# Packing the short sixth hidden tile of an expert stage, and moving its down adapter, output product and adapter sum

### What is the reference?

```python
def ffn(x, gate_w, w_up, w_gate, w_down, up_A, up_B, gate_A, gate_B, down_A, down_B):
    topw, sel = top_k(x @ gate_w.T, 2); topw = softmax(topw, axis=1)
    base_up, base_gate = xt @ w_up.T, xt @ w_gate.T                 # T x 704
    for e in range(8):
        c = sum(where(sel == e, topw, 0), axis=1)
        lo_up = 2.0 * (xt @ up_A[e].T @ up_B[e].T)
        lo_gate = 2.0 * (xt @ gate_A[e].T @ gate_B[e].T)
        ch = c[:, None] * (silu(base_up + lo_up) * (base_gate + lo_gate))
        mixed_h += ch
        lora_down += 2.0 * (ch @ down_A[e].T @ down_B[e].T)
    return mixed_h @ w_down.T + lora_down                           # x is added outside
```

### Which lines change?

The 64 real up rows and the 64 real gate rows of the sixth tile are put side by side in one 128-row weight tile, so that one group of matmuls gives both, in one PSUM bank: up in partitions 0 to 63, gate in 64 to 127. For the down adapter and the output product the sixth tile's low half is written into partitions 64 to 127 of the tile that has the high half in 0 to 63, over weights whose 64 rows are loaded twice; two matmuls take the place of three. The elementwise instructions on the sixth tile work on 64 partitions. In TensorE's order the down adapter takes the tile three steps back instead of two, and the output product stands behind step 4's up and gate products instead of ahead of them. The adapter sum moves a step later, and its split into halves becomes the first work of step 4 on ScalarE and VectorE. Their splits of the mixed tile move to the end of the step.

```diff
+FULL = HID // P
+LAST = HID - FULL * P
...
-EXPERT_WEIGHTS = (("au", [KT, P]), ("ag", [KT, P]), ("wu", [KT, HP]), ("wg", [KT, HP]), ("bu", [HP]), ("bg", [HP]),
+EXPERT_WEIGHTS = (("au", [KT, P]), ("ag", [KT, P]), ("wu", [KT, HP]), ("wg", [KT, FULL * P]), ("bu", [HP]), ("bg", [HP]),
...
+        return [((al, slice(0, FULL), al), src[0:FULL * P, :].rearrange("(t p) n -> p t n", p=P)),
+                ((slice(0, LAST), FULL, al), src[FULL * P:HID, :]),
+                ((slice(LAST, 2 * LAST), FULL, al), src[FULL * P:HID, :])]
...
+            "wu": [((al, al, slice(0, HID)), d["w_up"]),
+                    ((al, al, slice(HID, HP)), d["w_gate2"][:, :, FULL * P:HID])],
+             "wg": [((al, al, al), d["w_gate2"][:, :, 0:FULL * P])],
...
+             "bg": [((al, slice(0, FULL * P)), d["gate_b"][:, 0:FULL * P]),
+                    ((al, slice(HID, HP)), d["gate_b"][:, FULL * P:HID])],
...
+        def valid(h):
+            return slice(0, LAST if h % HT == FULL else P)
+        def gate_of(h):
+            h %= HT
+            return ps_g[h % 2][LAST:2 * LAST, :] if h == FULL else ps_g[h % 2][:]
+        def up_of(h):
+            h %= HT
+            return ps_g[h % 2][0:LAST, :] if h == FULL else ps_u[h % 2][:]
+        def low_of(hi, lo, h):
+            return (hi, slice(LAST, 2 * LAST)) if h % HT == FULL else (lo, slice(0, P))
+        def down_passes(pe, out, hi, lo, w_h, w_l, h, start, stop, swap):
+            terms = [(hi, w_h), (hi, w_l)] if h == FULL else [(hi, w_h), (lo, w_h), (hi, w_l)]
+            for m, (x, w) in enumerate(terms):
+                a, b = (x, w) if swap else (w, x)
+                last = pe.matmul(out, a, b, start=start and m == 0, stop=stop and m == len(terms) - 1)
+            return last
...
         @block.tensor
                         for h in range(HT):
-                            three_passes(pe, out, mix_h[:, h, tok], mix_l[:, h, tok],
-                                         wd_h[:, h, :], wd_l[:, h, :], h == 0, False)
+                            down_passes(pe, out, mix_h[:, h, tok], mix_l[:, h, tok],
+                                        wd_h[:, h, :], wd_l[:, h, :], h, h == 0, False, True)
...
             def step(n, h, k):
-                if h == 4 and live(n - 1, NBLK):
-                    if live(n, NBLK):
-                        pe.wait_ge(amf_done, 4 * (n + 1))
-                    output(n - 1, 1 - k)
                 if h == 5 and live(n + 1, NBLK):
                     a_x(n + 1, 1 - k)
                 if live(c, STEPS):
+                    if h == FULL:
+                        at_least(pe, p1_done, c - 1)
+                        for kt in range(KT):
+                            three_passes(pe, ps_g[j][:], wu_h[:, kt, hid], wu_l[:, kt, hid],
+                                         x2h[k][:, kt, :], x2l[k][:, kt, :], kt == 0, False)
+                        pe.wait_ge(aml_done, 4 * n + 2)
+                        for b_h, b_l, a in ((bu_h, bu_l, 0), (bg_h, bg_l, 1)):
+                            last = three_passes(pe, ps_g[j][:], b_h[:, hid], b_l[:, hid],
+                                                am_h[k][:, a, :], am_l[k][:, a, :], False, a == 1)
-                    for out, w_h, w_l, b_h, b_l, a, read in (
+                    for out, w_h, w_l, b_h, b_l, a, read in () if h == FULL else (
...
+                if h == 4 and live(n - 1, NBLK):
+                    if live(n, NBLK):
+                        pe.wait_ge(amf_done, 4 * (n + 1))
+                    output(n - 1, 1 - k)
                 if live(c - 1, STEPS):
...
-                    for out, b_h, b_l, a in ((ps_u[hh % 2], bu_h, bu_l, 2), (ps_g[hh % 2], bg_h, bg_l, 3)):
+                    up = ps_g[hh % 2] if hh == FULL else ps_u[hh % 2]
+                    for out, b_h, b_l, a in ((up, bu_h, bu_l, 2), (ps_g[hh % 2], bg_h, bg_l, 3)):
...
-                if live(c - 2, STEPS):
-                    hh = (h - 2) % HT
+                if live(c - 3, STEPS):
+                    hh = (h - 3) % HT
...
-                        pe.wait_ge(chl_done, 2 * (c - 2) + r + 1)
-                        last = three_passes(pe, ps_d[r][:], da_h[:, hh, :], da_l[:, hh, :],
-                                            ch_h[r][hh % 2][:], ch_l[r][hh % 2][:], hh == 0, hh == HT - 1)
+                        pe.wait_ge(chl_done, 2 * (c - 3) + r + 1)
+                        last = down_passes(pe, ps_d[r][:], ch_h[r][hh % 2][:], ch_l[r][hh % 2][:],
+                                           da_h[:, hh, :], da_l[:, hh, :], hh, hh == 0, hh == HT - 1, False)
...
         @block.scalar
+                if h == 4 and live(n - 1, NBLK):      # z_h: was h == 3, behind the ch_h pair
...
         @block.gpsimd
-                if h == 2 and live(n - 1, NBLK):
+                if h == 3 and live(n - 1, NBLK):      # z_f[0] + z_f[1]
...
         @block.vector
+                if h == 4 and live(n - 1, NBLK):      # z_l: was h == 3, behind ch_l and masked_ax
...
-                if h == 2 and live(n - 1, NBLK):
+                if h == 3 and live(n - 1, NBLK):      # ps_d -> z_f
```

More of the change, by code:

```diff
@@ L1217, in by_tiles @@
     def by_tiles(src):
-        full = HID // P
-        return [((al, slice(0, full), al), src[0:full * P, :].rearrange("(t p) n -> p t n", p=P)),
-                ((slice(0, HID - full * P), full, al), src[full * P:HID, :])]
+        return [((al, slice(0, FULL), al), src[0:FULL * P, :].rearrange("(t p) n -> p t n", p=P)),
+                ((slice(0, LAST), FULL, al), src[FULL * P:HID, :]),
+                ((slice(LAST, 2 * LAST), FULL, al), src[FULL * P:HID, :])]
     loads = {"au": [((al, al, al), d["up_a"])],
              "ag": [((al, al, al), d["gate_a"])],
-             "wu": [((al, al, slice(0, HID)), d["w_up"])],
-             "wg": [((al, al, slice(0, HID)), d["w_gate2"])],
+            "wu": [((al, al, slice(0, HID)), d["w_up"]),
+                    ((al, al, slice(HID, HP)), d["w_gate2"][:, :, FULL * P:HID])],
+             "wg": [((al, al, al), d["w_gate2"][:, :, 0:FULL * P])],
              "bu": [((al, slice(0, HID)), d["up_b"])],
-             "bg": [((al, slice(0, HID)), d["gate_b"])],
+             "bg": [((al, slice(0, FULL * P)), d["gate_b"][:, 0:FULL * P]),
+                    ((al, slice(HID, HP)), d["gate_b"][:, FULL * P:HID])],
              "da": by_tiles(d["down_a"]),
@@ L1411, in step @@
                     pe.wait_ge(aml_done, 4 * (nn + 1))
-                    for out, b_h, b_l, a in ((ps_u[hh % 2], bu_h, bu_l, 2), (ps_g[hh % 2], bg_h, bg_l, 3)):
+                    up = ps_g[hh % 2] if hh == FULL else ps_u[hh % 2]
+                    for out, b_h, b_l, a in ((up, bu_h, bu_l, 2), (ps_g[hh % 2], bg_h, bg_l, 3)):
                         last = three_passes(pe, out[:], b_h[:, prev], b_l[:, prev],
-                                            am_h[kk][:, a, :], am_l[kk][:, a, :], False, True, True)
+                                            am_h[kk][:, a, :], am_l[kk][:, a, :], False, hh != FULL or a == 3, True)
                     last.then_inc(ug1_done, 1)
-                if live(c - 2, STEPS):
-                    hh = (h - 2) % HT
-                    nn = n if h >= 2 else n - 1
+                if live(c - 3, STEPS):
+                    hh = (h - 3) % HT
+                    nn = n if h >= 3 else n - 1
                     if hh == 0:
@@ L1442, in step @@
                 j = h % 2
+                if h == 4 and live(n - 1, NBLK):
+                    act.wait_ge(zf_done, n)
+                    at_least(act, fin_done, 2 * (n - 1))
+                    act.activation(z_h[:], z_f[0][:], ACT.Copy).then_inc(zh_done, 1)
                 if live(c - 2, STEPS):
@@ L1447, in step @@
                         at_least(act, da_done, c - 3)
[L1448 to L1452, removed]
+                        on = valid(h - 2)
+                        act.activation(ch_h[r][j][on], ch_f[r][j][on], ACT.Copy).then_inc(chh_done, 1)
                 if h == 5 and live(n + 1, NBLK):
@@ L1456, in step @@
                     split_am(n, k, (2, 3))
+                if live(c, STEPS):
+                    act.wait_ge(ug0_done, c + 1)
+                    at_least(act, chl_done, 2 * (c - 1))
+                    at_least(act, mixf_done, c - 1)
+                    on = valid(h)
+                    act.activation(ch_f[0][j][on], up_of(h), ACT.Silu).then_inc(s0_done, 1)
+                if live(c - 1, STEPS):
+                    act.wait_ge(ug1_done, c)
+                    on = valid(h - 1)
+                    act.activation(ch_f[1][1 - j][on], up_of(h - 1), ACT.Silu).then_inc(s1_done, 1)
                 if live(c - 4, STEPS):
@@ L1462, in step @@
                     at_least(act, fin_done, 2 * nn)
[L1463 to L1472, removed]
+                    on = valid(hh)
+                    act.activation(mix_h[on, hh, :], mix_f[mix_slot(h, k)][on], ACT.Copy).then_inc(mixh_done, 1)
             split_am(0, 0, (0, 1))
@@ L1501, in step @@
                         pool.wait_ge(done, c)
```

(33 more changed lines are left out.)

### What does the profiler show before the change?

The page is one execution under the profiler, slowest core; times in us unless marked ns, Lnnn a source line. Parts: engine busy times, 40 slices in busy tenths (PEclk is TensorE's granted clock), DMA queues, the critical chain, the costliest instruction groups (busy, mean ns, idle before and its releaser), DMA issues. The chain is left out here.

```text
span 2081.3 us, 33996 instructions
## 1 busy us (share of the span) xinstructions
PE 1922.3 (92%) x11814; PEld 1697.1 (82%) x11814; DVE 1480.0 (71%) x2468; ACT 1081.5 (52%) x1881; POOL 1214.0 (58%) x1730
## 2 busy tenths in 40 slices
PE   3773999999999999999999999998976899999997
PEld 3772888888888888888888888887874688888886
DVE  5894778777777777777777777776556465666663
ACT  3664666556556556556556656554424333333331
POOL 2553666666666666666666666663543455555553
PEclk9886999999999999999999999999997999999998
DMA  3336424423434324433433433431745311211200
GB/s 104 121 131 165 95 63 94 100 65 80 100 67 78 104 65 77 104 66 75 105 66 74 105 70 71 84 62 28 197 142 216 107 56 61 61 51 55 56 21 21
DMA packets 137989, 180.25 MB, mean 87 GB/s; under 512 B 43216, under 2 KB 83312, under 8 KB 137840
## 3 DMA queue, kind: packets, MB, share of 16 engines
q1 hardware_dynamic: 137840, 178.34, 34.8%
HBM read 135.54 MB, written 42.76 MB: 86 GB/s over the span
## 5 line engine op out<-in xcount | busy, mean ns | idle before, releaser
L602 POOL TENSOR_SCALAR mix_dec<-mix_cum,c_cumT 128x256 f32<-128x256 f32 (+1 forms) x1024 | 416.3, 425 | 399.0 <-DVE mix_ps_c L768 390.8
L642 PE MATMUL mix_ps_c<-mix_bc 128*128 128x128 f32 (+1 forms) x3072 | 547.4, 271 | 1.5 <-DVE mix_m_l L777 1.1
L760 DVE TENSOR_TENSOR mix_bc<-mix_ps_p,mix_bc 128x512 fp32r<-128x512 f32 x512 | 347.0, 687 | 191.3 <-ACT mix_bc L723 123.8
L642 PEld LDWEIGHTS mix_ps_c<-mix_bc 128*128 128x128 f32 x3072 | 459.6, 190 | 19.1 <-issue 3.2
L730 ACT ACTIVATE mix_m_h<-mix_ps_c 128x384 fp32r<-128x384 f32 x512 | 249.2, 492 | 412.3 <-DVE mix_ps_c L768 411.9
L71 PE MATMUL mix_ps_p<-m_xh,mix_w_h 128*128 128x512 f32 x1024 | 401.0, 392 | 14.4 <-DVE mix_w_l L737 10.5
L72 PE MATMUL mix_ps_p<-m_xl,mix_w_h 128*128 128x512 f32 x1024 | 401.0, 392 | 0.0
L73 PE MATMUL mix_ps_p<-m_xh,mix_w_l 128*128 128x512 f32 x1024 | 400.5, 391 | 0.0
L608 POOL TENSOR_TENSOR mix_dec<-mix_dec,mix_mask 128x512 f32<-128x512 f32 x256 | 331.1, 1294 | 21.3
L768 DVE TENSOR_TENSOR mix_ps_c<-mix_ps_c,mix_dec 128x384 f32<-128x384 f32 x512 | 283.9, 560 | 66.2 <-PE mix_ps_c L642 65.6
L777 DVE TENSOR_TENSOR mix_m_l<-mix_ps_c,mix_m_h 128x384 fp32r<-128x384 f32 x512 | 274.3, 550 | 22.2 <-ACT mix_m_h L730 4.7
(11 more groups left out here) (235 smaller groups left out, 3302.7 us busy)
## 6 DMA issues: line engine op xcount, KB each, us to landing
mix_cum<-cum_scratch SPq DMA_DIRECT2D x64, 1024.0 KB, 9.2
vT_scratch<-e_vs SPq DMA_DIRECT2D x16, 512.0 KB, 3.0
val_scratch<-e_vtok SPq DMA_DIRECT2D x16, 512.0 KB, 2.7
mix_w_raw<-w_bc SPq DMA_DIRECT2D x32, 256.0 KB, 4.3
mix_vst<-val_scratch SPq DMA_DIRECT2D x128, 64.0 KB, 7.0
mix_vT<-vT_scratch SPq DMA_DIRECT2D x64, 128.0 KB, 2.9
y_scratch<-mix_yst SPq DMA_DIRECT2D x64, 128.0 KB, 2.5
out_yb<-y_scratch SPq DMA_DIRECT2D x64, 128.0 KB, 2.9
```

The lines of the kernel that those rows point to most:

```text
L602: last = pool.tensor_scalar(dec[t % 3][:, s, c * SEQ:c * SEQ + w], cum[i % 3][:, j, s * SEQ + c * P:(s + 1) * SEQ], ncumT[:, tile, g * GH ...
L642: return pe.matmul(ps_c[:, s, c * SEQ:c * SEQ + SEQ - c * P], bc[t % 2][:, keys, 0, own], bc[t % 2][:, queries, 1, seen], start=c == 1 and ...
L760: v.tensor_tensor(bc[t % 2][:, 1, b, :], ps_p[(2 * t + b) % PB][:], f32(bc[t % 2][:, 0, b, :]), ALU.subtract).then_inc(bl_done, 1)
```

### How fast was the old version?

| what | value |
|---|---|
| time, median of 3 runs | 2082.69 us |
| the profiled execution, its own time | 2083.16 us |
| its span, first to last instruction | 2081.3 us |
| PE (TensorE matmul) busy over the span | 1922.3 us (92%) |
| DVE (VectorE) / ACT (ScalarE) / POOL (GpSimd) busy | 1480.0 / 1081.5 / 1214.0 us |
| mean granted TensorE clock | 0.962 |
| experts' stage, steady blocks | from about 1640 us to 2031 us of the span |

### Did it help?

New time over old: 0.9883, so faster.

The changed kernel takes 2056.22 us (median of 4 runs, 2054.74 to 2063.75) against 2081.84 us before (4 runs): a ratio of 0.9883, 95% interval [0.9864, 0.9901], about 24 us off. The forecast was 2066 us, 2060 to 2076.

What follows compares the result with a forecast made beforehand. The prediction took TensorE to bound the experts' stage: 8 x (2.3 matmuls + 0.3 output wait - 0.6 other waits) = 16, plus 1 for the tail, 17 us off, so 2066 us, with 2060 to 2076 us for 8 times in 10.

Steps and rivals of the forecast that it cites:

- Matmuls: Experts' stage on TensorE: eight fewer 512-column and four fewer 256-column matmuls save 2.3 us a block, 18 us in eight.
- The output's wait: TensorE's 2.1 us wait for the mixed tile's low half before the outputs should go, about 0.3 us a block.
- The waits for SiLU and the adapter sum: TensorE's waits may grow, with 0.46 us less work from the shorter down adapter; charged 0.6 us a block.
- The strongest way to the other side: Shorter sixth step starves TensorE by 3 us each block, giving about 2088 us; chance of slower 0.05.
- The tail: Chain through all engines after the last block: earlier split and shorter output give back about 1 us.
- The other engines: VectorE, ScalarE and GpSimd keep their instruction counts, get no shorter on 64 partitions, and have slack.

### Why the forecast had the direction and missed the size

**The main cause.** Two things shorten a block of the experts' stage from 55.21 to 52.33 us, by 2.88. Packing the sixth tile removes eight 512-column and four 256-column matmuls, which at the spacing of the trace is 2.29 us. The other 0.6 us are waits that the new order removes. Over eight blocks that is 23 us; the measured gain is 24 us (ratio 0.9883, interval 0.9864 to 0.9901), and the stage, from its first matmul to the end of the span, became 21 and 24 us shorter in the two profiled executions of the changed kernel. The two parts don't simply add: packing alone took 0.43% off (2072.43 us) and the order alone 0.38% (2071.63 us), each by its ratio to the kernel before timed beside it and with intervals that overlap. Both together took 1.17%, more than the sum, because packing alone lets waits grow by 1.3 us a block, and the order takes these out again.

**Matmuls: right.** The forecast said that TensorE bounds the stage and that 2.3 us a block leave with the matmuls. The spacing stayed at 0.23 and 0.12 us, at a granted clock of 1.00, which of the two levels is the upper one (2.4 GHz). What is left after the packing fills the block: 52.01 of 52.35 us have a matmul running. Zeros cost what numbers do: the matmuls of the sixth tile before, half of it zeros, start 227 ns apart like any other. The Trainium skill, "TensorE: Matmul & The Clock Gate", section "Back-to-back issue gap", gives about 216 ns for an isolated 512-column matmul and about 131 ns for one in a stream of weight loads and matmuls. This trace, a stream with 227 ns, is 5% above the first and far from the second, and the measurement decides.

**The output's wait: right in direction.** Forecast: 0.3 us less a block, as the output product now stands behind the products of the fourth step. It was 0.49 us, and it went to nothing.

**The waits for SiLU and the adapter sum: the step that failed.** The forecast charged 0.6 us a block, because the sixth tile's down adapter, two matmuls shorter, leaves TensorE 0.46 us less work behind the second expert's products. Measured in the changed kernel, the SiLU gap fell from 0.55 to 0.35 us and the sum's stayed (0.52 and 0.51): 0.2 us less instead of 0.6 more. With the 0.2 us that the output's wait was under-counted, a block gained 2.9 instead of 2.0 us, 7 us in eight blocks. That is the difference between the 17 us forecast and the 24 us measured; the other 3 us between 2066 and 2056.22 are inside the spread of runs (the changed kernel gave 2051.51 to 2063.75 us in eight).

The charge had its reason right and left out what stands against it. The new order without the packing brought the two gaps together from 1.07 to 0.47 us, and the packing on top of it brought them to 0.86: 0.39 us more, all at the adapter sum (0.10 to 0.51), where the shorter down adapter leaves 0.46 us less work. So the step that failed is that the forecast put at nothing the 0.60 us that the moves give back. It looked at TensorE's order and passed over one move in the order of ScalarE and VectorE, the split of the mixed tile into halves from ahead of SiLU and the gate products to behind them. Packing alone, with the splits still ahead, let these two gaps grow by 0.73 us, near the charge, and with those of the output and the down adapter all waits by 1.3 us. The changed kernel with only this split put back ahead lost 14 us (2070.75 us, blocks of 54.38 us). The timeline shows how. Around the step in which the adapter sum is scaled, VectorE, GpSimd and then TensorE, kernel before:

```profile
1843.11 1.78 DVE L1565 TENSOR_TENSOR ffn_mix_l<-ffn_mix_f,ffn_mix_h 128x512 fp32r<-128x512 f32 x1
1844.81 0.68 DVE L1569 TENSOR_TENSOR ffn_ch_f<-ffn_ps_g,ffn_ch_f 128x512 f32<-128x512 f32 x1
1845.41 0.67 DVE L1572 TENSOR_TENSOR ffn_ch_f<-ffn_ps_g,ffn_ch_f 128x512 f32<-128x512 f32 x1
...
1842.60 1.74 POOL L1502 TENSOR_TENSOR ffn_ch_f<-ffn_ch_f,ffn_wbc 128x512 f32<-128x512 f32 x1
1846.17 1.67 POOL L1502 TENSOR_TENSOR ffn_ch_f<-ffn_ch_f,ffn_wbc 128x512 f32<-128x512 f32 x1 [1.83 <-DVE ffn_ch_f L1572]
...
1843.95 0.39 PE L71 MATMUL ffn_ps_d<-ffn_ch_h,m_xh 128*128 128x512 f32 x1
1851.17 0.49 PE L71 MATMUL ffn_ps_d<-ffn_ch_h,m_xh 128*128 128x512 f32 x1 [0.26 <-DVE ffn_z_f L1542]
```

and after:

```profile
1844.19 0.69 DVE L1605 TENSOR_TENSOR ffn_ch_f<-ffn_ps_g,ffn_ch_f 128x512 f32<-128x512 f32 x1 [0.89 <-ACT ffn_ch_f L1505]
1845.41 0.69 DVE L1617 TENSOR_TENSOR ffn_ch_f<-ffn_ps_g,ffn_ch_f 128x512 f32<-128x512 f32 x1 [0.53 <-ACT ffn_ch_f L1509]
1846.02 0.68 DVE L1624 TENSOR_TENSOR ffn_mix_l<-ffn_mix_f,ffn_mix_h 128x512 fp32r<-128x512 f32 x1
...
1846.18 1.67 POOL L1548 TENSOR_TENSOR ffn_ch_f<-ffn_ch_f,ffn_wbc 128x512 f32<-128x512 f32 x1 [1.73 <-DVE ffn_ch_f L1617]
...
1844.58 0.39 PE L1318 MATMUL ffn_ps_d<-ffn_ch_h,m_xh 128*128 128x512 f32 x1
1851.43 0.49 PE L1318 MATMUL ffn_ps_d<-ffn_ch_h,m_xh 128*128 128x512 f32 x1 [0.25 <-DVE ffn_z_f L1593]
```

In both, the chain to the adapter sum's scaling runs through the second expert's gate product, GpSimd's weighting of it, ScalarE's rounding and VectorE's low half. TensorE has issued the second expert's products by 1843.95 us before and 1844.58 after (the start of its next matmuls), and the gate product ends 2.1 us behind that before and 1.5 us after. Before, the split (L1565) took 1.78 us, beside a GpSimd instruction, and held both gate products up; after, it comes behind them. Of this 0.6 us about 0.25 go again further down: from GpSimd's start (1846.17 and 1846.18) to the down adapter's first matmul it is 5.00 us before and 5.25 after, since VectorE's low halves of the expert products now meet GpSimd more often (last section) and the last of them ends at 1850.10 instead of 1849.83. The whole chain, from 1843.95 to 1851.17 and from 1844.58 to 1851.43, is 0.37 us shorter, which nearly pays for the 0.46 us that the shorter down adapter takes away.

How much of the SiLU gaps needed this move stays open. The wait before the block's second step is for the sixth tile's SiLU, which in the packed kernel no longer reads the bank that TensorE writes next; a looser semaphore there was not tried.

**The late split has a price, and the output's move pays it.** Packing with late splits but with the output still in front of the fourth step's products gained nothing over packing alone (2071.11 us, blocks of 54.28 us): the SiLU gaps fell from 1.35 to 0.34 us a block and the output's wait rose from 0.67 to 1.96. With the output behind those products (18 matmuls, 4.1 us) it is gone. The pair does it; either half without the other leaves blocks of about 54.3 us.

**What did not matter.** The down adapter three steps back, with the sum scaled a step later, was undone alone: 2057.48 us, blocks of 52.32 us, as with it. The split of the sum first in its step and the later addition of the output were not tried apart.

**The strongest way to the other side** did not come: the shorter sixth step starving TensorE by 3 us a block. The packing alone came nearest, with 1.3 us. **The tail** after the last block, forecast to give about 1 us, shows nothing: from the last output's start to the end it was 15.7 us before, and 14.5 and 15.7 us in two executions of the changed kernel. **The other engines** kept their instruction counts (DVE 2468, ACT 1881, POOL 1730), as forecast; that they have slack was right of their busy time, not of their order.

### What carries over to other kernels?

Where one engine is busy without a pause, count its instructions first; with the waits measured apart, that term held to about a tenth of a microsecond a block. But a stage this tight has gaps because helper engines work in program order, so read their part of a diff as closely as TensorE's: an operation that nobody waits for, standing ahead of one that TensorE waits for, cost it 2 us a block here. Moving it back made another consumer wait, so look in the same step for who reads it next, and test such moves as pairs: here neither gained anything without the other. And when a tile moves to another bank, look whether the old semaphore counts still say what the data need.

### What did the runs show of the hardware?

VectorE's subtraction with both operands in SBUF and a GpSimd instruction take turns, and the one that starts second waits for the first. Where VectorE starts first or alone it takes 0.68 to 0.69 us: L1624 at 1846.02 starts 0.16 us ahead of GpSimd, and GpSimd's weighting, which takes 1.29 us where no such instruction of VectorE overlaps it, takes 1.67. Where GpSimd is already running, VectorE takes longer, up to 1.8 us: L1565 at 1843.11, while GpSimd's weighting ran from 1842.60 to 1844.34, ended 0.55 us behind it. From 1640 to 2000 us that holds for each of the 60 such cases before and the 96 after (0.55 to 0.59 us behind GpSimd's end). The gate product, which reads one operand from PSUM, stays at 0.69 us beside GpSimd (after, both start at 1859.02 us). The Trainium skill, "SBUF — State Buffer", section "Who interferes with whom", says that a VectorE instruction with two SBUF inputs contends with a GpSimd instruction that reads SBUF; these rows agree.

It is also why VectorE's busy time in a block rose from 33.6 to 39.7 us while the block grew shorter: in the new order the expert products' split starts behind a running GpSimd instruction nearly always (84 of 86 times, before 47 of 80), while the mixed tile's 128-row splits all start ahead of it (before, 7 of 38 came behind). The two groups of VectorE's lines from 1640 to 2000 us, before and then after (count, busy time, mean ns, idle time ahead of them):

```profile
L1535 DVE TENSOR_TENSOR ffn_ch_l<-ffn_ch_f,ffn_ch_h 128x512 fp32r<-128x512 f32 x80 | 82.9, 1036 | 73.8 <-ACT ffn_ch_h L1448 72.8
L1565 DVE TENSOR_TENSOR ffn_mix_l<-ffn_mix_f,ffn_mix_h 128x512 fp32r<-128x512 f32 x38 | 33.6, 885 | 0.1
```

```profile
L1586 DVE TENSOR_TENSOR ffn_ch_l<-ffn_ch_f,ffn_ch_h 128x512 fp32r<-128x512 f32 x72 | 110.2, 1531 | 13.6 <-ACT ffn_ch_h L1494 8.9
...
L1624 DVE TENSOR_TENSOR ffn_mix_l<-ffn_mix_f,ffn_mix_h 128x512 fp32r<-128x512 f32 x34 | 23.2, 681 | 0.0
```

This is not free: VectorE scales the adapter sum behind the first of them, and that is where the 0.25 us of the chain above go.

Half the partitions save little or no time: SiLU takes 0.58 us on 128 partitions (at 1831.09 us) and on 64 (at 1831.57 us), and VectorE's gate product 0.69 us on either (means over 1640 to 2000 us: 693 ns on 64, 687 and 692 on 128). As the forecast had it, the packing pays on TensorE alone, by fewer matmuls.
